# A recommender tower: layer 0 products split into high and low parts by GpSimd, with a rearranged head

### Which function is being tuned?

```python
e = jnp.stack([tbl_0[ids[:, 0]], ..., tbl_38[ids[:, 38]]], axis=1)     # (512, 39, 16)
x0 = xk = e
outs = []
for idx, s in enumerate([128, 128, 128]):
    w = weights[idx].reshape(39, fk, s)                                # fk = 39, 128, 128
    out = jnp.einsum('bid,bjd,ijs->bsd', x0, xk, w) + biases[idx][None, :, None]
    outs.append(out)
    xk = out
z = jnp.sum(jnp.concatenate(outs[1:], axis=1), axis=-1)                # (512, 256)
h = jnp.concatenate([z, dense_ctx], axis=1)                            # (512, 272)
h = jnp.maximum(h @ W_top1 + b_top1, 0.0)
h = jnp.maximum(h @ W_top2 + b_top2, 0.0)
y = h @ W_top3
```

### What does the change do?

Six of the seven chunks of layer 0 (0 to 5) are no longer multiplied in fp32. GpSimd, after each product, rounds it to a high part in fp32r and subtracts that from the product for a low part; both go into one of three slots, which TensorE's use of the chunk frees. TensorE then does three fp32r passes, as in layer 1, with w0 split in the same way once in the head. The first group is left with its fp32 products, and so is chunk 6 of all groups. Chunk 0 moves from behind bank 8 to behind bank 4 of tile 0 (in the first group behind bank 1 of tile 1), chunk 4 from behind bank 8 to behind bank 6 of tile 2. GpSimd's order becomes: product, split, for each chunk, with two gathers behind chunk 3, three behind chunk 4 and five behind the spreading.

In the head the loads of a group are waited for in six parts instead of three, the first group's spreading goes from GpSimd to VectorE, the first x1 is taken in two parts (first tile, the rest), the split of the context rows moves from the tail to ScalarE and VectorE in the head, and VectorE's first w1 split waits for the first group's gathers. Some buffers share the space of the `terms` tiles.

```diff
--- before.py
+++ after.py
@@ -64,9 +64,15 @@
 SPLITS = 4
 SPLIT_COLS = FIELDS * S // SPLITS
 STORE_DMAS = 3
-PART_OF_CHUNK = (0, 0, 1, 1, 2, 2, 2)
+PART_OF_CHUNK = (0, 0, 1, 2, 3, 4, 5)
+PARTS = PART_OF_CHUNK[-1] + 1
 LOAD_DMAS = [sum(1 + 2 * (c == 0) + 2 * (c == FULL_CHUNKS) for c in range(CHUNKS) if PART_OF_CHUNK[c] == part)
-             for part in range(3)]
+             for part in range(PARTS)]
+SPLIT_CHUNKS = (0, 1, 2, 3, 4, 5)
+SLOTS = 3
 def fields_of(bank):
@@ -85,7 +91,9 @@
-LAYER0_AT = ((0, 8), (1, 3), (1, 8), (2, 3), (2, 8), (3, 1), (3, 3))
+LAYER0_AT = ((0, 4), (1, 3), (1, 8), (2, 3), (2, 6), (3, 1), (3, 3))
+FIRST_CHUNK_LATER = (1, 1)
 X1_HIGH_AT = (3, 2)
 X1_LOW_AT = (3, 2)
 WARM_PRODUCTS = 5
@@ -113,12 +121,12 @@
         field_base = sb("field_base", [P, BLOCKS * GROUPS * GATHERS], I32)
         ids_block = sb("ids_block", [P, GROUPS * GATHERS], I32)
         w0_pair = sb("w0_pair", [CHUNK_ROWS, CHUNKS, S])
-        w0_swap = sb("w0_swap", [CHUNK_ROWS, CHUNKS, S])
+        w0_high = sb("w0_high", [CHUNK_ROWS, len(SPLIT_CHUNKS), S], F32R)
+        w0_low = sb("w0_low", [CHUNK_ROWS, len(SPLIT_CHUNKS), S], F32R)
         w1_high = sb("w1_high", [P, FIELDS * S], F32R)
         w1_low = sb("w1_low", [P, FIELDS * S], F32R)
         w2 = sb("w2", [P, FIELDS * S])
         w_top1 = sb("w_top1", [P, 2, TOP1])
-        w_top1c = sb("w_top1c", [CTX_ROWS, TOP1])
         w_top1c_parts = sb("w_top1c_parts", [CTX_ROWS, TOP1], F32R)
         w_top2 = sb("w_top2", [P, TOP1 // P, TOP2])
         w_top3 = sb("w_top3", [P, TOP2 // P])
...
@@ -139,10 +146,18 @@
         pairs = [sb(f"pairs{n}", [CHUNK_ROWS, CHUNKS, GROUP]) for n in range(2)]
         firsts = [sb(f"firsts{n}", [CHUNK_ROWS, GROUP]) for n in range(2)]
         fields_twice = [sb(f"fields_twice{n}", [LAST_ROWS, GROUP]) for n in range(2)]
+        pair_high = [sb(f"pair_high{n}", [CHUNK_ROWS, GROUP], F32R) for n in range(SLOTS)]
+        pair_low = [sb(f"pair_low{n}", [CHUNK_ROWS, GROUP], F32R) for n in range(SLOTS)]
         x1_high = [sb(f"x1_high{n}", [P, GROUP], F32R) for n in range(2)]
         x1_low = [sb(f"x1_low{n}", [P, GROUP], F32R) for n in range(2)]
         terms = [sb(f"terms{n}", [P, S, TERMS]) for n in range(2)]
+        w0_swap = terms[1][0:CHUNK_ROWS, :, :].rearrange("p s t -> p (s t)")[:, 0:CHUNKS * S]\
+            .rearrange("p (c s) -> p c s", s=S)
+        w_top1c, ctx_t = (terms[0][0:CTX_ROWS, :, :].rearrange("p s t -> p (s t)")[:, 512 * h:512 * (h + 1)]
+                          for h in range(2))
         chain = [sb(f"chain{n}", [P, 2, S]) for n in range(2)]
         x2 = [sb(f"x2_{n}", [P, S]) for n in range(2)]
         spread = [sb(f"spread{n}", [P, GROUP_TILES, FIELDS + 1, TILE_ROWS]) for n in range(2)]
@@ -150,8 +165,10 @@
         z1 = sb("z1", [P, ROWS])
         z2 = sb("z2", [P, ROWS])
-        h1 = sb("h1", [P, TOP1 // P, ROWS])
-        h2 = sb("h2", [P, TOP2 // P, ROWS])
+        flat = terms[0][:, :, :].rearrange("p s t -> p (s t)")
+        h1 = flat[:, 0:TOP1 // P * ROWS].rearrange("p (m r) -> p m r", r=ROWS)
+        h2 = flat[:, TOP1 // P * ROWS:(TOP1 + TOP2) // P * ROWS].rearrange("p (m r) -> p m r", r=ROWS)
         y_sb = sb("y_sb", [1, ROWS])
         warm = sb("warm", [P, 1])
...
@@ -260,6 +284,12 @@
                 cs = slice(SPLIT_COLS * c, SPLIT_COLS * (c + 1))
                 sp.dma_start(w2[:, cs], a["w1"][:, cs]).then_inc(s_w1[c], 16)
+            sp.wait_ge(s_zero, 2)
+            for r in range(3):
+                rows = slice(CTX_STEP * r, CTX_STEP * r + CTX)
+                sp.dma_start(w_top1c[rows, :], a["w_top1c"]).then_inc(s_ctx, 16)
+                sp.dma_start(ctx_t[rows, :], a["ctx_t"]).then_inc(s_ctx, 16)
             def store_group(g):
@@ -311,11 +341,6 @@
             sp.wait_ge(s_w1l, SPLITS)
             sp.dma_start(w2[:, :], a["w2"]).then_inc(s_w2, 16)
             sp.dma_start(w_top1[:, :, :], a["w_top1"]).then_inc(s_late, 16)
-            sp.wait_ge(s_zero, 2)
-            for r in range(3):
-                rows = slice(CTX_STEP * r, CTX_STEP * r + CTX)
-                sp.dma_start(w_top1c[rows, :], a["w_top1c"]).then_inc(s_late, 16)
-                sp.dma_start(ctx_t[rows, :], a["ctx_t"]).then_inc(s_late, 16)
             sp.dma_start(w_top2[:, :, :], a["w_top2"]).then_inc(s_late, 16)
             sp.dma_start(w_top3[:, :], a["w_top3"]).then_inc(s_late, 16)
             sp.dma_start(b_top1[:, :], a["b_top1"]).then_inc(s_late, 16)
@@ -371,42 +396,57 @@
                     .then_inc(s_spread, 1)
             pool.wait_ge(s_mask, 2 * GROUP_TILES)
-            spread_rows(0, 0)
             pool.wait_ge(s_prod, CHUNKS)
+            def split(n, g, c):
+                q, at = n * GROUPS + g, SPLIT_CHUNKS.index(c)
+                slot, k = at % SLOTS, rows_of(c)
+                if at >= SLOTS:
+                    pool.wait_ge(s_chunk, q * CHUNKS + (SPLIT_CHUNKS[at - SLOTS] + 1))
+                else:
+                    last = max(x for x in range(len(SPLIT_CHUNKS)) if x % SLOTS == slot)
+                    pool.wait_ge(s_chunk, (q - 1) * CHUNKS + (SPLIT_CHUNKS[last] + 1))
+                p = pairs[g % 2][0:k, c, :]
+                pool.wait_ge(s_prod, q * CHUNKS + (c + 1))
+                pool.sem_inc(s_carry_pool, 1)
+                nc.gpsimd.tensor_copy(pair_high[slot][0:k, :], p).then_inc(s_phigh, 1)
+                pool.wait_ge(s_phigh, (q - 1) * len(SPLIT_CHUNKS) + (at + 1))
+                nc.gpsimd.tensor_tensor(pair_low[slot][0:k, :], p, pair_high[slot][0:k, :], ALU.subtract)\
+                    .then_inc(s_plow, 1)
             def body(n, more):
                 for g in range(1, GROUPS + more):
                     mine = more or g == 1
-                    for c in range(3):
-                        if g == 1 and c == 2:
-
-                            for buf in range(2):
-                                pool.wait_ge(s_gather[buf], n * (16 * GATHERS * GROUPS // 2)
-                                             + 16 * GATHERS * (2 - buf))
-                            take_ids(n, GROUPS if more else 1)
-                            pool.wait_ge(s_idsb, n + 1)
+                    def gathers(js):
+                        for j in js:
+                            if mine:
+                                k = (g - 1) * GATHERS + j
+                                gather(g + 2, j, ids_block[:, k:k + 1])
+                    def lists():
+                        for buf in range(2):
+                            pool.wait_ge(s_gather[buf], n * (16 * GATHERS * GROUPS // 2)
+                                         + 16 * GATHERS * (2 - buf))
+                        take_ids(n, GROUPS if more else 1)
+                        pool.wait_ge(s_idsb, n + 1)
+                    for c in range(CHUNKS):
+                        if g == 1 and c == 3:
+                            lists()
                         products(nc.gpsimd, *group_of(n, g), c)
-
-                    for j in range(GATHERS):
-                        if j >= 2 and j % 2 == 0 and 2 + j // 2 < CHUNKS:
-                            products(nc.gpsimd, *group_of(n, g), 2 + j // 2)
-                        if mine:
-                            k = (g - 1) * GATHERS + j
-                            gather(g + 2, j, ids_block[:, k:k + 1])
+                        if c in SPLIT_CHUNKS:
+                            split(*group_of(n, g), c)
+                        gathers({3: range(2), 4: range(2, 5)}.get(c, ()))
                     spread_rows(*group_of(n, g))
+                    gathers(range(5, GATHERS))
             blocks(pool, body)
-
-
-            pool.wait_ge(s_late, 16 * LATE)
-            pool.sem_inc(s_carry_pool, 1)
-            nc.gpsimd.tensor_copy(ctx_parts[:, :], ctx_t[:, :]).then_inc(s_ctxh, 1)
-            nc.gpsimd.tensor_copy(w_top1c_parts[:, :], w_top1c[:, :]).then_inc(s_ctxh, 1)
-            pool.wait_ge(s_ctxh, 2)
-            for low, parts, whole in ((2, ctx_parts, ctx_t), (1, w_top1c_parts, w_top1c)):
-                rows = slice(CTX_STEP * low, CTX_STEP * low + CTX)
-                nc.gpsimd.tensor_tensor(parts[rows, :], whole[rows, :], parts[rows, :], ALU.subtract)\
-                    .then_inc(s_ctxl, 1)
         @block.tensor
@@ -427,9 +467,17 @@
                     pe.wait_ge(s_x1l, q)
                     pe.wait_ge(s_tokens, q)
                 k, first, last = rows_of(c), c == 0, c == CHUNKS - 1
-                pe.wait_ge(s_prod, q * CHUNKS + (c + 1))
-                mm = nc.tensor.matmul(x1_ps[:, :], w0_pair[0:k, c, :], pairs[g % 2][0:k, c, :],
-                                      start=first, stop=last)
+                if c not in SPLIT_CHUNKS or isinstance(n, int) and n * GROUPS + g == 0:
+                    pe.wait_ge(s_prod, q * CHUNKS + (c + 1))
+                    mm = nc.tensor.matmul(x1_ps[:, :], w0_pair[0:k, c, :], pairs[g % 2][0:k, c, :],
+                                          start=first, stop=last)
+                else:
```

(75 more changed lines are left out.)

### What did one profiled run look like?

One profiled execution on the slowest core, in us unless ns is written; L12 is line 12 of the kernel. 1 busy time (PEld: TensorE's weight loads), 2 busy tenths in 40 slices (PEclk: granted clock), 3 DMA queues, 4 the chain that ended last, 5 costly groups with the idle time before them and its releaser, 6 DMA issues.

```text
span 673.7 us, 11371 instructions
## 1 busy us (share of the span) xinstructions
PE 641.5 (95%) x2738; PEld 476.0 (71%) x2738; DVE 526.1 (78%) x1193; ACT 491.2 (73%) x1597; POOL 333.4 (49%) x294
## 2 busy tenths in 40 slices
PE   0579999999999999999999999999999999999998
PEld 0247777777778777777778777777778777777767
DVE  2447888899883988988884898888894898989950
ACT  2137888888774888878884787888884787888951
POOL 6788858283741828374660837466470606030000
PEclk9998999999999999999999999999999999999999
DMA  6567621313040130404040030404040040000000
GB/s 211 135 176 216 168 67 31 101 11 122 5 127 3 24 107 10 122 3 129 1 130 1 11 122 3 128 2 130 1 121 10 4 123 0 1 0 1 1 0 1
DMA packets 57085, 43.18 MB, mean 64 GB/s; under 512 B 37269, under 2 KB 40202, under 8 KB 56901
## 3 DMA queue, kind: packets, MB, share of 16 engines
q1 hardware_dynamic: 51909, 41.34, 20.8%
q0 software_dynamic: 5120, 1.29, 2.4%
HBM read 40.67 MB, written 1.94 MB: 63 GB/s over the span
## 4 chain that ended last, share of the span: by engine, by line
PE 85%; issue 6%; POOL 5%; DVE 3%; DVEq 0%; DMA 0%; ACT 0%; SPq 0%; POOLq 0%
PE bank L466 20%; PE bank L468 19%; PE bank L467 19%; PE x_ps L431 13%; PE g_ps L489 5%; PE g_ps L479 5%; POOL emb L351 5%; DVE chain L775 3%; PE turn_ps L417 1%; PE bank L526 1%; PE bank L509 1%; PE bank L515 1%; DVE x L754 1%; PE x_ps L526 0%; POOL spread L367 0%
## 5 line engine op out<-in xcount | busy, mean ns | idle before, releaser
L620 ACT ACTIVATE terms<-bank,x_tokens 128x128 f32<-128x128 f32 x1472 | 452.3, 507 | 126.3 <-PE bank L468 117.8
L466 PE MATMUL bank<-w_high,x_high 128*128 128x512 f32 (+1 forms) x640 | 304.7, 476 | 3.2 <-DVE x_low L741 1.8
L468 PE MATMUL bank<-w_high,x_low 128*128 128x512 f32 (+1 forms) x640 | 249.4, 390 | 0.0
L467 PE MATMUL bank<-w_low,x_high 128*128 128x512 f32 (+1 forms) x640 | 248.8, 389 | 0.0
L775 DVE SCALAR_TENSOR_TENSOR chain<-bank,x_tokens,chain 128x128 f32<-128x128 f32 x768 | 216.4, 342 | 28.3 <-PE bank L468 26.9
L754 DVE TENSOR_REDUCE x<-terms 128x64 f32<-128x1600 f32 x128 | 231.5, 1809 | 0.0
L466 PEld LDWEIGHTS bank<-w_high,x_high 128*128 128x128 f32 x640 | 120.6, 188 | 56.1 <-issue 21.7
L467 PEld LDWEIGHTS bank<-w_low,x_high 128*128 128x128 f32 x640 | 120.9, 189 | 43.1 <-issue 20.9
L367 POOL TENSOR_TENSOR spread<-x_tokens,row_mask 128x1248 f32<-128x1248 f32 x16 | 37.6, 2351 | 225.8 <-ACT x_tokens L604 225.7
L351 POOL DMA_INDIRECT emb<-in_tables,ids_block x130 | 125.1, 962 | 30.0 <-issue 28.7
L468 PEld LDWEIGHTS bank<-w_high,x_low 128*128 128x128 f32 x640 | 120.3, 188 | 26.1
(11 more groups left out here) (51 smaller groups left out, 180.5 us busy)
## 6 DMA issues: line engine op xcount, KB each, us to landing
pairs<-x_scratch SPq DMA_DIRECT2D x96, 234.0 KB
firsts<-x_scratch SPq DMA_DIRECT2D x16, 234.0 KB
w<-in_w SPq DMA_DIRECT2D x4, 624.0 KB, 9.3
fields_twice<-x_scratch SPq DMA_DIRECT2D x32, 78.0 KB
pairs<-x_scratch SPq DMA_DIRECT2D x32, 78.0 KB
w<-in_w SPq DMA_DIRECT2D x1, 2496.0 KB, 12.6
emb<-in_tables,ids_block POOLq DMA_INDIRECT x130
x_scratch<-emb SPq DMA_DIRECT2D x16, 72.0 KB
```

Of the source, the lines that this page charges most:

```text
L466: nc.tensor.matmul(ps, high, w1_high[:, ws], start=True, stop=False)
L467: nc.tensor.matmul(ps, high, w1_low[:, ws], start=False, stop=False)
L468: nc.tensor.matmul(ps, low, w1_high[:, ws], start=False, stop=True).then_inc(s_y, 1)
L620: ins = nc.scalar.activation(terms[t % 2][:, :, ACT_FIELDS.index(i)], bank[k % RING][:, S * r:S * (r + 1)], ACT.Copy, scale=x0_tokens[t // ...
```

### How long did it take before?

| | before |
|---|---|
| median of 3 runs | 675.17 us (673.53 to 675.69) |
| the profiled execution, its time and its span | 675.7 us, 673.7 us |
| mean granted TensorE clock | 0.997 of full speed |
| busy over the span: TensorE, VectorE, ScalarE, GpSimd | 641.5, 526.1, 491.2, 333.4 us |
| busy in 122 to 158 us: TensorE, VectorE, ScalarE, GpSimd | 35.95, 31.70, 29.62, 20.67 us of 36.00 |
| TensorE's only wait for products of GpSimd (group 1) | 1.6 us |
| first layer 1 pass, and last one's end (the tail begins) | 40.66 us, 644.3 us |

### Did it help?

The edit saved 1.5% of the run time.

The changed kernel takes 664.39 us in the median of 4 runs (662.51 to 665.41), the kernel before on the same chips 674.35 us. The ratio is 0.9847, with a 95% interval of 0.9817 to 0.9878: faster by 1.5%, 10 us. The profiled execution took 665.41 us, its span is 663.6 us.

What follows compares the result with a forecast made beforehand. TensorE was taken to bound the kernel: 14 us from fp32r passes plus 2 from the head less 6 of new waits on GpSimd gave 10 us net, so 665.0 us, range 658.5 to 671.5.

Steps and rivals of the forecast that it cites:

- TensorE bounds the kernel, and a split chunk saves it 0.155 us, 14 us in 90 chunks: Layer 0 chunks on TensorE: three fp32r passes take 0.70 us instead of 0.86, 14.0 us over 90 chunks.
- A group on GpSimd comes to about 36 us against 35.7 on TensorE: GpSimd's 23.3 us a group plus 12.6 for six splits; TensorE 35.7, or about 38 in the mean with layer 2.
- it keeps up over a block: GpSimd, at about 36 us a group, just keeps up with TensorE over a block, but not in the first one.
- The new waits in the first block cost 6 us: First block, where GpSimd starts only after 30 gathers: 6 us of new TensorE waits, swallowing most of the head's gain.
- The head gives perhaps 2 us: Start of the kernel: perhaps 2 us more gained, by an earlier first tile.
- The first tile starts earlier by the finer loads and the x1 in two parts: Head of the kernel: an earlier first tile, as the source of the perhaps 2 us gained there.
- The tail hardly changes: End of the kernel: hardly any change in time, with no term in the sum.
- The strongest way to the other side: GpSimd's 117-partition casts and subtractions run slower, 39 us a group; TensorE follows throughout, about 678 us; slower had 0.08.

### Why the predicted time was right and its sum was not

The prediction was 665.0 us: 14 us gained by fp32r passes, about 2 us by the head, 6 us lost to new waits on GpSimd. The kernel took 664.39 us, 10 us less than before. The main cause is another: **the gain is in the main that of the moved chunk places, and the split, which is most of the change, brings nothing net that the runs can show.** With the head and places of the change, but all chunks in fp32 and no split, the kernel took 664.94 us (ratio 0.9855, 0.9834 to 0.9875; the changed kernel's is 0.9847, 0.9817 to 0.9878). The kernel before with only the places moved took 666.18 us (ratio 0.990, 0.988 to 0.992).

In medians: from 674.7 us the rearrangement alone, places and head, leads to 664.9 (-9.8), three passes without GpSimd's split work to 650.7 (-14.3), and that work brings it back to 664.4 (+13.7).

The traces are compared by one mark in each tile of 128 tokens, the start of the third pass of the short bank; a group has four tiles. A plain group is one without layer 2's products; 11 of the 15 distances from a group to the next are such, three have layer 2's products, and one is that of group 0. Banks are counted from 0.

Point by point:

- *TensorE bounds the kernel, and a split chunk saves it 0.155 us, 14 us in 90 chunks.* Right. With everything else equal a plain group without a wait for GpSimd went from 35.94 us, with all chunks in fp32, to 34.96 us with six of them split, 0.16 for each, and the whole from 664.94 to 650.69 us when GpSimd's split work was left out.
- *A group on GpSimd comes to about 36 us against 35.7 on TensorE.* Right for GpSimd: 36.34 to 36.62 us in the first block, with the cast at 612 ns and the subtraction at 1293 ns for 117 partitions, where the tail of the kernel before had 609 for 80 and 1290 for 16. The Trainium skill ("GPSIMD Engine Reference", 3.1 Elementwise) puts a two-input operation there at about 2.6 cycles for each element on a core and an N=2048 add at 4497 ns; scaled to 512 elements that is an estimate of 1.1 us, and the trace with 1.29 us is a little above it. TensorE's plain group was shorter than put, 34.96 us. The 35.7 started from 36.6 us, the distance between two spreadings of GpSimd, where the marks of TensorE give 36.25 for the kernel before, and it left out the 0.31 that the places gained. So GpSimd lagged by 1.4 us in each group until layer 2 came. That it keeps up over a block was right: four of its groups take about 145.5 us, three plain groups and one with layer 2 on TensorE 3 * 34.96 + 43.67 = 148.6.
- *The new waits in the first block cost 6 us.* The term that was mis-sized: 13.7 us, the difference that leaving out GpSimd's split work made. The recorded waits are 8.5 us, 7.5 of them in the first block, and the clock makes it worse. After a wait of 2.12 us for a low part TensorE worked at a granted clock of 0.50, 1.2 GHz, for about 3 us: that tile took 15.08 us instead of 9.59, of which 3.49 are waits (1.37 and 2.12) and 2.0 are not, 1.7 of them by the granted clock of these stretches. After one of 1.17 us in group 2 the tile took 12.28 instead of 9.29, of which 1.8 are not wait; the granted clock was 0.66 and 0.50 in the 4 us behind it. The Trainium skill ("TensorE: Matmul & The Clock Gate", What's actually happening) has the same two levels, and activity as what releases the higher one; the trace agrees, with 0.50 behind the wait and 1.00 again once the passes had run on.
- *The head gives perhaps 2 us.* The step that failed: the sum had no term for the moved places. Places and head together gave 9.8 us, and the places alone 7.0 in the timed runs (5.4 to 8.1 by the interval), more than the passes did net. In each plain group of the kernel before, TensorE reached bank 7 of tile 0 while VectorE's chain still read it, as the old place of chunk 0 lies behind bank 8. The timeline of the kernel before, where passes otherwise come every 0.23 us:

```profile
428.81 0.39 PE L468 MATMUL bank<-w_high,x_low 128*128 128x512 f32 x1
429.25 0.19 PEld L466 LDWEIGHTS bank<-w_high,x_high 128*128 128x128 f32 x1 [0.48 <-DVE chain L775]
429.25 0.50 PE L466 MATMUL bank<-w_high,x_high 128*128 128x512 f32 x1
429.59 0.40 PE L467 MATMUL bank<-w_low,x_high 128*128 128x512 f32 x1
```

  There are 0.44 and 0.34 us from start to start, 0.31 more than two passes need. With chunk 0 behind bank 4 its 0.86 us come ahead of bank 7, and VectorE has caught up. The waits of TensorE's weight loads for that chain, in the kernel before and then with only the places moved (us in total, times, longest):

```profile
PEld bank L466 <- DVE chain L775: 9.9, 20, 1.0
```

```profile
PEld bank L467 <- DVE chain L778: 2.2, 6, 0.4
```

  36.25 became 35.94 us in each of 11 plain groups, 3.4 us. With the old places put back in the changed kernel the plain group grew again, from 34.96 to 35.29 us, so it is the place and not the kind of product. In the groups with layer 2 the same chain held TensorE up at bank 7 of tile 2 as well, ahead of the old place of chunk 4:

```profile
221.34 0.19 PEld L466 LDWEIGHTS bank<-w_high,x_high 128*128 128x128 f32 x1 [0.96 <-DVE chain L775]
221.34 0.50 PE L466 MATMUL bank<-w_high,x_high 128*128 128x512 f32 x1 [0.53 <-DVE chain L775]
```

  With the new places all three of the groups with layer 2 take 44.64 us, where they took 45.73, 45.35 and 44.96: 2.1 us. And in group 0 the kernel before waited 1.6 us for GpSimd's first product, which was followed by a granted clock of 0.64 and 0.51 from 50 to 54 us. Asking for it three banks later left a wait of 0.19 us and no low clock, and the group went from 38.75 to 35.86 us (2.9 us, in the traces). Together with 1.1 us ahead of the first mark, which also varies from run to run, this is the 9.45 us by which the last mark came earlier in the traces. The timed runs show 7.0 for it. The 5.5 us of the plain groups and of those with layer 2 are the same in two traces of the kernel with the old places, within 0.3; moving the first chunk 0 alone gave only 0.6 us in the medians (0.3 to 2.5 by the interval), so the part of group 0 and of the start is the uncertain one.
- *The first tile starts earlier by the finer loads and the x1 in two parts.* Not shown: the first layer 1 pass came at 39.96 instead of 40.66 us, but at 38.80 to 41.17 us in the five traces with the new head and at 39.57 to 40.66 in the three with the old one. What the head gives beside the places is open between 1.2 us (666.18 against 664.94 us, from different chips) and 3 us (by the ratios 0.990 and 0.9855).
- *The tail hardly changes.* Right: 33.5 us from the last mark to the end, both times.
- *The strongest way to the other side: GpSimd slower at 117 partitions, 39 us for a group, 678 us in all.* It did not come: the durations were those of the tail rows. But in the first block TensorE followed GpSimd, as that rival has it for the whole kernel.

So two errors of nearly the same size met: 8 us too few for the places and the head, 8 us too few for the waits. That the time came within 0.6 us was luck, by their cancelling. A kernel with one split fewer shows that the balance can be moved: with five split chunks it took 660.57 us (ratio 0.9782, 0.9751 to 0.9813). GpSimd had 2 us less to do in each group there and TensorE 0.17 us more, and TensorE's waits for low parts fell from 8.5 to 4.6 us.

Open: how much of the 13.7 us is low clock in the mean of executions. The trace gives the 8.5 us of waits and 3.8 us beyond them in the two tiles with the low clock, most of it the clock; it is one execution.

### What carries over to other kernels?

When work is moved from the bounding engine to a helper, compare the helper's time for a round with the new, shorter time of the bounding engine, and price the start, where the helper has no lead yet, apart from the mean; then try moving a little less than the mean would allow, which here (five chunks instead of six) was 3.8 us faster. A wait of the bounding TensorE of one to two microseconds can cost twice its length, as the granted clock can fall behind it; it did so behind some of the waits here. Changing the place of a product in the stream is a change with a price of its own: look in the rows for a start-to-start distance that is longer than the passes need, even where the engine counts as busy in 35.95 of 36.00 us, and look at the waits of the weight loads.

### What did the runs show of the hardware?

- An fp32r pass of 512 columns comes every 0.233 us at the full clock, while a full fp32 product of the same columns holds TensorE for 0.86 us. Three passes take 0.70 us and save 0.16 us. The Trainium skill ("TensorE: Matmul & The Clock Gate", Wait — 56ns, not 53.3ns?) has 215.7 ns for a warm matmul of 512 columns; the fp32 product takes four times that, the fp32r passes here are 8% longer than it, and the measurement decides.
- Five waits for GpSimd were each followed by passes at 1.2 GHz: 2.12 and 1.17 us in the changed kernel, 1.56 us in the kernel before, 1.84 us with five split chunks and 3.23 us with the old places. A stretch of 2 us at a granted clock of 0.50 to 0.52 came within 4 us of their end. Waits of 1.81 us that ended at 50 us and of 1.37 us that ended at 66 us, in the same execution as the first two, were not: there the granted clock stayed at 1.00 from 50 to 72 us. The length of the wait alone does not tell.
- GpSimd's cast to fp32r of 512 columns took 609 ns at 80 partitions and 612 at 117, its subtraction 1290 ns at 16 partitions and 1293 at 117: the number of partitions made no difference.
